# A fused attention and feed-forward kernel: keys of the first pass from transposed tokens instead of TensorE transposes

## The chip, the cores and the metric

One Trainium2 chip, eight cores, one launch. Each core owns 2048 of the 16384 tokens as queries and reads all tokens as keys and values; nothing is exchanged between cores. The metric is the device time in microseconds of the slowest core.

## What is computed

A layer on x of 16384 tokens by 1024, with weights Wq, Wk, Wv of 1024x1024 and a feed-forward part of 1024 to 4096 to 1024 with ternary weights and 8-bit activations:

```
n = layernorm(x)
q, k, v = n Wq' + bq, n Wk' + bk, n Wv' + bv
z = softmax(q k' / 32) v
x = x + layernorm(z)
x = x + layernorm(W2 q(gelu(W1 q(layernorm(x)))))     q() rounds each token to 8 bits
```

LayerNorm here is (x - mean) / sqrt(var + 1e-5), with no weights of its own. The bias bk and every term that is the same for all keys of a query drop out of the softmax.

## The kernel before, in words

The score of a query and a key is n_q (Wq' Wk) n_k plus a term of the key alone (bq Wk n_k). So the kernel forms the product M of the query and key weights once, multiplies the core's own 2048 tokens by it (query rows), and uses the normalised tokens themselves as keys and as values; Wv is applied at the end to z.

*Order of the work.* Four stretches follow each other. In the start (to about 138 us) the weights are loaded and cast, M is formed in eight PSUM banks `mb`, evicted as `m_lo` and `m_hi`, its squares are summed for a score scale, the first eight pairs of token tiles are normalised and turned, and the query rows are formed in `gb`. Then come 128 units, u = 0 to 127 (`NU`): two passes over the keys, each for 1024 of the core's queries, 64 units a pass. A pass has 16 blocks of 1024 keys (bb), a block four units, one for each pair of 128-query tiles. Last comes the feed-forward part.

*A unit.* The scores of 256 queries against 1024 keys (dimension 1024) are a 2x2 block product with seven products instead of eight (`product`, line 1007, four matmuls of 512 columns each); sums and differences of the key quarters (`key_sums`, `last_key_sum`, GpSimd, lines 519 to 534) and of the query quarters are its inputs. VectorE combines the products (`start_combine`, `end_combine`: u L1378, wb L1382, cb L1388, L1393 and L1401, maxima L1399 and L1408, nbm L1417), ScalarE takes exponentials into `pb` (L1837), TensorE turns `pb` through PSUM `tb` (L1017), ScalarE copies it to `pt` (L1766), and TensorE multiplies with the tokens `vb` (`values`, L1089) for the unit before. VectorE adds the result to `z_acc` with a rescale (L1352). The sixth product waits for u, the seventh for cb L1388.

*Token pairs in the first pass.* Tokens come in pairs p of two tiles of 128 (`pair`). SP loads pair u + 7 in unit u (`load_x`, L725), VectorE takes its statistics (`ln_tile`, L1233 to L1237; tile 0 at the start of a unit, tile 1 late in the unit before or after by its order), GpSimd forms 1/deviation and the bias (`ln_columns`, L476 to L484), and ScalarE writes the normalised fp16 tile into `vb` (`normalise`, L1676). In units 3 to 58 TensorE turns both tiles of pair u + 5 (`turn_k`, eight transposes each, L1017 with input `vb`) between the value products, ScalarE copies each to the key buffer `kb` (`turned_k`, L1774), and GpSimd forms the four differences. The last of them counts up `t_ok`; the first score product of a block waits for it. SP stores normalised tiles (`store_xn`, L733) and key pairs (`store_k`, L739), both to be loaded again in the second pass.

*What sets the order.* Each engine's instructions are written out by hand in one order, with semaphores between them; there is no planner. SP issues every DMA of the first pass, in order: in unit u it does load x of pair u + 7 (which waits for the normalising of pair u + 5, as there are two buffers), store of the normalised pair u + 5, store of key pair u + 4. A DMA whose wait is open holds up all behind it.

Of the kernel before, what the change touches and what calls it, by code (L numbers as in the profile page):

```python
# [52 lines left out]
def build_program():  # L53
    nc = bass.Bass("TRN2", target_bir_lowering=False)

    x_in = nc.dram_tensor("x_in", [S_TOT, E], F32, kind="ExternalInput").ap()
    wq_in = nc.dram_tensor("wq_in", [E, E], F32, kind="ExternalInput").ap()
# [12 lines left out]
    k_scr = nc.dram_tensor("k_scr", [64, P, 28, P], F16, kind="Internal").ap()  # L70
    gq_scr = nc.dram_tensor("gq_scr", [P, 4, 16, P], F16, kind="Internal").ap()
# [4 lines left out]
    with ExitStack() as ctx:  # L76
# [18 lines left out]
        def at(name, shape, dtype, off):  # L95
# [15 lines left out]
        R_N = region(2 * KIB)  # L111

# [17 lines left out]
              for i in range(2)]  # L130

# [64 lines left out]
        bcol = cols("bcol", [EC])  # L196
        bqs = cols("bqs", [EC])
# [75 lines left out]
        wq_ld = [sem(f"wq_ld{i}") for i in range(4)]  # L273
        wk_ld = [[sem(f"wk_ld{h}{i}") for i in range(4)] for h in range(2)]
# [26 lines left out]
        xn_st = [sem(f"xn_st{i}") for i in range(4)]  # L301
        k_st = [sem(f"k_st{i}") for i in range(8)]
# [110 lines left out]
        for u in range(NU):  # L413
            if u:
                order += [("p", u - 1, 0), ("p", u - 1, 1)]
            if 3 <= u < 59:
                order += [("k", u + 5, 0), ("k", u + 5, 1)]
# [15 lines left out]
        def m_rows(e_):  # L433
            return m_lo[:, e_, :] if e_ < 4 else m_hi[:, e_ - 4, :]

        with nc.Block() as block:
# [3 lines left out]
            def _(g):  # L440
# [29 lines left out]
                def ln_columns(lp):  # L470
# [39 lines left out]

                def key_sums(p):
# [5 lines left out]
                    else:  # L517
                        g.wait_ge(a_tb, turn["k", p, 1] + 1)
# [110 lines left out]
                for u in range(NU):  # L629
# [9 lines left out]
                    if 3 <= u < 59:  # L639
                        key_sums(u + 5)  # L640
                        last_key_sum(u + 5)
# [72 lines left out]
            def _(s):  # L714
# [21 lines left out]

                def store_k(p):
# [49 lines left out]

                for c in range(4):
                    s.dma_start(
                        out=wq_f[:, 2 * c:2 * c + 2, :],  # L790
                        in_=wq_in[2 * c * P:(2 * c + 2) * P, :].rearrange(
                            "(d p) e -> p d e", d=2)).then_inc(wq_ld[c], 16)
                    s.dma_start(
                        out=wk_f[c][:, :, 0:512],
                        in_=wk_in[2 * c * P:(2 * c + 2) * P, 0:512].rearrange(
                            "(d p) e -> p d e", d=2)).then_inc(wk_ld[0][c], 16)
                for c in range(4):
                    s.dma_start(
                        out=wk_f[c][:, :, 512:1024],
                        in_=wk_in[2 * c * P:(2 * c + 2) * P,  # L800
                                  512:1024].rearrange(
                            "(d p) e -> p d e", d=2)).then_inc(wk_ld[1][c], 16)
# [110 lines left out]
            def _(pe):  # L913
# [13 lines left out]


                for d in range(EC):
                    pe.wait_ge(wq_ct, d + 1)  # L930
                    pe.wait_ge(wk_ct, d + 1)
                    for e_ in range(EC):
                        mm = pe.matmul(mb[e_][:],  # L933
                                       wq_b[:, d, e_ * P:(e_ + 1) * P],
                                       wk_b[:, d, 0:512], start=(d == 0),
                                       stop=(d == EC - 1))
                        if d == EC - 1:
# [1034 lines left out]
```

## Time and profile before

| | us |
|---|---|
| median of three runs | 2552.7 |
| the runs | 2552.09, 2552.7, 2911.39 |
| profiled execution, its own time | 2553.01 |
| its span on the slowest core (core 1) | 2551.4 |
| spans of the eight cores | 2534.1 to 2551.4 |

The span runs from the first to the last instruction of a core; the profiled execution's own time is 1.6 us more. The granted clock of TensorE is the mean over the span, 0.991 to 0.994 of 2.4 GHz on all cores. In the views, PE is TensorE, DVE is VectorE, ACT is ScalarE, POOL is GpSimd and SP the engine that issues DMAs; a tile's name on the left of `<-` is what is written.

### The profile page before, as it was taken

To read this page: it belongs to the slowest core of one execution; us is meant where nothing else is said; L and a number is where in the kernel's file an instruction comes from. 1 tells how busy PE (TensorE), PEld (TensorE's weight loads), DVE (VectorE), ACT (ScalarE), POOL (GpSimd) and SP (SyncE) were. 2 spreads that over 40 slices of the span, in tenths; PEclk is the share of its full clock that TensorE was granted. 3 is DMA by queue.
4 is the path that set the end of the run, shared out by engine and by line. 5 is a ranking of instruction groups with operands and counts; after the bars stand their busy time and mean duration, and the time that the engine had idled before them with its cause. 6 is when DMAs were issued, how large, how long until landed. Compare 5 with 4: busy or idle time off the path is not lost.

```text
span 2551.4 us, 48120 instructions; the slowest of 8 cores (2534.1 to 2551.4 us)
## 1 busy us (share of the span) xinstructions
PE 2480.7 (97%) x14276; PEld 1233.5 (48%) x14276; DVE 1733.9 (68%) x2662; ACT 1481.7 (58%) x1931; POOL 705.0 (28%) x1309
## 2 busy tenths in 40 slices
PE   6899999999999999999999999999999799999998
PEld 2445555555555555444444444444444344444443
DVE  4457777777777777766666667888876555555653
ACT  4436666666666666345656655556653555556653
POOL 1634444444444443301111111111111122222221
PEclk9899999999999999999999999999999999999999
DMA  7525455455455454436555646766756211111000
GB/s 240 198 92 165 157 172 183 157 171 183 158 170 184 158 169 171 150 128 211 180 190 185 226 165 201 242 213 206 226 185 179 97 42 42 34 42 40 28 17 25
DMA packets 126907, 381.65 MB, mean 150 GB/s; under 512 B 18112, under 2 KB 30400, under 8 KB 126528
## 3 DMA queue, kind: packets, MB, share of 16 engines
q1 hardware_dynamic: 106528, 308.31, 36.2%
q0 software_dynamic: 20128, 70.27, 8.7%
q8 instruction: 124, 2.03, 0.3%
q14 instruction: 127, 1.04, 0.1%
HBM read 265.29 MB, written 115.34 MB: 149 GB/s over the span
## 4 chain that ended last, share of the span: by engine, by line
PE 94%; DMA 2%; DVE 1%; issue 1%; ACT 1%; SPq 1%; POOL 0%; DVEq 0%; ACTq 0%; POOLq 0%
PE Z L1089 34%; PE X L1007 30%; PE dn L1176 9%; PE up L1158 8%; PE tb L1017 8%; PE gb L981 2%; PE pj L1134 2%; DMA wk_f<-wk_in 1%; DMA zn_scr<-zn 1%; PE mb L949 1%; SPq L866 0%; PE ts L923 0%; PE mb L933 0%; DVE hmx L1539 0%; ACT vb L1676 0%
## 5 line engine op out<-in xcount | busy, mean ns | idle before, releaser
L1089 PE MATMUL Z<-vb,pt 128*128 128x512 f16 x4096 | 924.5, 379 | 0.2 <-ACT pt L1766 0.2
L1007 PE MATMUL X<-kb,qa 128*128 128x512 f16 x3584 | 839.2, 379 | 2.3 <-DVE cb L1388 1.2
L1089 PEld LDWEIGHTS Z<-vb,pt 128*128 128x128 f16 x4096 | 396.3, 98 | 457.4 <-issue 1.9
L1007 PEld LDWEIGHTS X<-kb,qa 128*128 128x128 f16 x3584 | 339.3, 98 | 369.0 <-issue 10.3
L1837 ACT ACTIVATE pb<-cb,nbm,sc 128x1024 f16<-128x1024 f32 x256 | 316.8, 1238 | 305.7 <-DVE nbm L1417 266.7
L1352 DVE SCALAR_TENSOR_TENSOR z_acc<-z_acc,alpha,Z 128x512 f32<-128x512 f32 x480 | 358.1, 746 | 120.3 <-PE Z L1089 110.9
L1766 ACT COPY pt<-tb 128x1024 f16<-128x1024 f16 x256 | 259.1, 1012 | 239.5 <-PE tb L1017 239.5
L1158 PE MATMUL up<-w,xqt 128*128 128x512 fp8e4 x1024 | 233.8, 382 | 1.8 <-ACT xqt L1793 1.6
L1176 PE MATMUL dn<-w,hqt 128*128 128x512 fp8e4 x1024 | 227.2, 380 | 0.0
L1393 DVE TENSOR_TENSOR cb<-wb,X 128x512 f32<-128x512 f32 x128 | 88.0, 687 | 157.2 <-PE X L1007 157.1
L1399 DVE TENSOR_REDUCE mxc<-cb 128x1 f32<-128x1024 f32 x128 | 156.1, 1220 | 31.8 <-DVE cb L1393 31.8
L1017 PEld LDWEIGHTS tb<-ident,pb 128*128 128x128 f16 x2048 | 135.9, 98 | 69.2 <-issue 10.9
L1017 PE MATMUL tb<-ident,pb 128*128 128x128 f16 x2048 | 156.7, 219 | 7.5 <-ACT pb L1837 4.2
L1774 ACT COPY kb<-tb 128x1024 f16<-128x1024 f16 x112 | 113.4, 1012 | 84.2 <-PE tb L1017 84.2
L1408 DVE TENSOR_REDUCE mxc<-cb 128x1 f32<-128x1024 f32 x128 | 155.1, 1211 | 0.1
L1176 PEld LDWEIGHTS dn<-w,hqt 128*128 128x128 f16 x1024 | 99.2, 98 | 114.8 <-issue 1.7
L1158 PEld LDWEIGHTS up<-w,xqt 128*128 128x128 f16 x1024 | 98.8, 99 | 114.0 <-issue 6.3
L1676 ACT ACTIVATE vb<-xst,lnb,rstd 128x1024 f16<-128x1024 f32 x128 | 151.7, 1239 | 0.0
L1810 ACT COPY p1s<-X 128x512 f32<-128x512 f32 x128 | 75.0, 586 | 83.4 <-PE X L1007 83.4
L1531 DVE SCALAR_TENSOR_TENSOR hf<-up,s,b 128x512 f32<-128x512 f32 x128 | 93.0, 748 | 41.1 <-PE up L1158 38.6
L1561 DVE SCALAR_TENSOR_TENSOR ob<-dn,s,b 128x1024 f32<-128x1024 f32 x15 | 19.3, 1284 | 148.9 <-PE dn L1176 148.9
L1382 DVE TENSOR_TENSOR wb<-u,X 128x512 f32<-128x512 f32 x128 | 88.0, 687 | 42.4 <-PE X L1007 29.7
(162 smaller groups left out, 2725.4 us busy)
## 6 DMA issues: line engine op xcount, KB each, us to landing
xst<-x_in SPq DMA_DIRECT2D x64, 1024.0 KB, 6.5
k_scr<-kb SPq DMA_DIRECT2D x64, 896.0 KB, 9.2
kb<-k_scr SPq DMA_DIRECT2D x64, 896.0 KB, 7.8
xn_scr<-vb SPq DMA_DIRECT2D x64, 512.0 KB, 7.6
vb<-xn_scr SPq DMA_DIRECT2D x32, 1024.0 KB, 7.8
wst<-w1t POOLq DMA_DIRECT2D x64, 512.0 KB, 6.4
wst<-w2t POOLq DMA_DIRECT2D x64, 512.0 KB, 5.5
w_scr<-w SPq DMA_DIRECT2D x64, 128.0 KB, 5.8
```

Of the source, the lines that this page charges most:

```text
L1007: mm = pe.matmul(bank[:], q[:, a + c, :], k[:, :, c, :], start=(first and c == 0), stop=(last and c == 3), skip_group_check=not first)
L1017: mm = pe.transpose(tb[:, c, :], tile[:, c * P:(c + 1) * P], ident[:])
L1089: mm = pe.matmul(Z[n % 3][:], pt[i][:, kt, :], vb[:, vslot(bb, kt), cs], start=(kt == 0), stop=(kt == EC - 1))
L1158: mm = pe.matmul(up[n % 3][:], xqt[t % 2][:, e_, :], w1[:, e_, j * 512:(j + 1) * 512], start=(e_ == 0), stop=(e_ == EC - 1))
L1176: mm = pe.matmul(dn[:, cs], hqt[:, c, :], w2[:, c, cs], start=(c == 0), stop=(c == HC - 1))
L1352: v.scalar_tensor_tensor(out=zs[:, cs], in0=zs[:, cs], scalar=alpha[:, u % 4, i:i + 1], in1=Z[n % 3][:], op0=ALU.mult, op1=ALU.add).then_i ...
L1399: v.reduce_max(out=mxc[:, 0:1], in_=cb[0][:], axis=AX)
L1408: done(v.reduce_max(out=mxc[:, 1:2], in_=cb[1][:], axis=AX))
L1676: a.activation(out=vb[:, lo + i, :], in_=xst[b][:, i, :], func=AF.Identity, bias=lnb[:, r, i:i + 1], scale=rstd[:, r, i:i + 1]).then_inc(a ...
L1766: a.copy(out=pt[i][:], in_=tb[:]).then_inc(a_tb, 1)
L1774: a.copy(out=kb[bb % 2][:, p % 4, 8 * i:8 * i + 8, :], in_=tb[:]).then_inc(a_tb, 1)
L1837: a.activation(out=pb[i][:], in_=cb[i][:], func=AF.Exp, bias=nbm[:, bb % 2, pr, i:i + 1], scale=sc[:], accum_out=rsum[:, u % 2, i:i + 1]). ...
```

## The change

1. The host also passes the tokens transposed: `xt_in`, for each tile [feature in chunk, chunk, token], fp32.
2. In the first pass, units 3 to 58, the keys are made from it on GpSimd: key = transposed token times 1/deviation of that token. The deviations of a pair, a column of 128 per tile, are stored to DRAM (`r_scr`) and loaded back as a row on all partitions (`rb`). The mean is not subtracted. The key turns on TensorE, their ScalarE copies and their semaphores are gone.
3. So that the mean drops out of the scores, every row of the key weights has its mean subtracted as it is cast to bf16: VectorE sums the row, ScalarE adds minus the mean in the cast.
4. The product of query and key weights is now formed by row halves: the first four row blocks over all key columns, then the other four. The query weights are loaded and cast in column halves, the key weights whole; evictions, squares and the order of the start's key turns, normalising and copies on all engines are rearranged for it.

```diff
+                def make_keys(p):
+                    bb, k = p // 4, kb[p // 4 % 2][:, p % 4]
+                    g.wait_ge(kx_ld, 48 * (p - 7))
+                    g.wait_ge(prod_mm, prod(4 * bb - 5, 4))
+                    g.wait_ge(k_st[p % 8], 16 * (p // 8))
+                    for i in range(2):
+                        g.tensor_tensor(
+                            out=k[:, 8 * i:8 * i + 8, :], in0=xt[i][:],
+                            in1=rb[:, i:i + 1, :].to_broadcast([P, EC, P]),
+                            op=ALU.mult).then_inc(g_kx, 1)
...
                 def ln_columns(lp):
+                    if lp >= 10:
+                        g.wait_ge(r_st, 32 * (lp - 9))
...
+                def store_r(p):
+                    s.wait_ge(g_ln, p + 1)
+                    for i in range(2):
+                        s.dma_start(
+                            out=r_scr[p, i].rearrange("(t o) -> t o", o=1),
+                            in_=rstd[:, p % 2, i:i + 1]).then_inc(r_st, 16)
+                def load_r(p):
+                    s.wait_ge(r_st, 32 * (p - 7))
+                    s.wait_ge(g_kx, 2 * (p - 8))
+                    s.dma_start(out=rb[:], in_=r_scr[p].partition_broadcast(P)
+                                ).then_inc(kx_ld, 16)
+                def load_xt(p, i):
+                    if p == 8:
+                        s.wait_ge(d_sq, 8)
+                    else:
+                        s.wait_ge(g_kx, 2 * (p - 9) + i + 1)
+                    s.dma_start(out=xt[i][:], in_=xt_in[pair(p)[i]]
+                                ).then_inc(kx_ld, 16)
...
                 for u in range(NU):
                     if 3 <= u < 59:
+                        store_r(u + 5)
+                        load_xt(u + 5, 0)
+                        load_r(u + 5)
+                        load_xt(u + 5, 1)
                         if 10 <= u + 7 < 64:
                             load_x(u + 7)
                         store_xn(u + 5)
...
-                    if 3 <= u < 59:
-                        turn_k(u + 5, 0)
...
-                    if 3 <= u < 59:
-                        turn_k(u + 5, 1)
...
+                def key_mean(d):
+                    v.wait_ge(wk_ld[d // 2], 16)
+                    done(v.reduce_sum(out=ksum[:, d:d + 1],
+                                      in_=wk_f[d // 2][:, d % 2, :], axis=AX))
+                    v.tensor_scalar(out=knm[:, d:d + 1],
+                                    in0=ksum[:, d:d + 1], scalar1=-1.0 / E,
+                                    scalar2=None, op0=ALU.mult
+                                    ).then_inc(d_km, 1)
...
+                def cast_k(d):
+                    a.wait_ge(wk_ld[d // 2], 16)
+                    a.wait_ge(d_km, d + 1)
+                    a.activation(out=wk_b[:, d, :],
+                                 in_=wk_f[d // 2][:, d % 2, :],
+                                 func=AF.Identity, bias=knm[:, d:d + 1]
+                                 ).then_inc(wk_ct, 1)
...
-                def turned_k(p, i):
-                    a.copy(out=kb[bb % 2][:, p % 4, 8 * i:8 * i + 8, :],
-                           in_=tb[:]).then_inc(a_tb, 1)
```

In GpSimd's order `make_keys(u + 5)` stands in unit u after `ln_columns(u + 6)` and before `key_sums(u + 5)`. There are two buffers for transposed tiles, one for each tile of a pair, and one for the rows of deviations.

## Rows read from the trace of the kernel before

**Rows 1.** The page's busy time, share and instructions by engine.

```profile
PE 2480.7 (97%) x14276; PEld 1233.5 (48%) x14276; DVE 1733.9 (68%) x2662; ACT 1481.7 (58%) x1931; POOL 705.0 (28%) x1309
```

**Rows 2.** The chain that ended last, share of the span by engine.

```profile
PE 94%; DMA 2%; DVE 1%; issue 1%; ACT 1%; SPq 1%; POOL 0%; DVEq 0%; ACTq 0%; POOLq 0%
```

**Rows 3.** Windows: stretch, its us, busy us by engine, PEclk, DMA share, GB/s.

```profile
0.00:40.00 40.00, 18.88 (x65) 7.07 (x65) 8.85 (x15) 8.92 (x15) 5.60 (x21) 0.96 0.87 253
400.00:600.00 200.00, 200.00 (x1254) 103.98 (x1253) 157.18 (x245) 136.19 (x177) 88.17 (x151) 1.00 0.52 166
614.00:617.00 3.00, 3.00 (x17) 1.36 (x15) 2.79 (x5) 1.66 (x2) 0.19 (x1) 1.00 0.71 193
1400.00:1600.00 200.00, 200.00 (x1094) 97.37 (x1093) 139.47 (x202) 114.33 (x180) 27.06 (x73) 1.00 0.59 202
```

**Rows 4.** Timeline of one first-pass unit: start, us, engine, line, operation.

```profile
604.88 1.89 PE L1007 MATMUL X<-kb,qa 128*128 128x512 f16 x8
...
607.17 1.16 POOL L519 TENSOR_TENSOR kb<-kb 128x512 f16<-128x512 f16 x1
...
609.23 2.75 PE L1007 MATMUL X<-kb,qa 128*128 128x512 f16 x12
609.41 0.69 DVE L1388 TENSOR_TENSOR cb<-wb,X 128x512 f32<-128x512 f32 x1 [0.24 <-DVE wb L1382]
...
613.47 0.37 SPq L725 DMA_DIRECT2D xst<-x_in  x1
613.54 0.61 PE L1017 MATMUL tb<-ident,vb 128*128 128x128 f16 x8
...
615.93 0.22 DVE L1417 SCALAR_TENSOR_TENSOR nbm<-mxc,nsc,nbm 128x2 f32<-128x2 f32 x1
...
619.62 1.89 PE L1007 MATMUL X<-kb,qa 128*128 128x512 f16 x8
```

**Rows 5.** Timeline of one second-pass unit on PE, its two ends.

```profile
1308.50 1.89 PE L1007 MATMUL X<-kb,qa 128*128 128x512 f16 x8
...
1322.34 1.89 PE L1007 MATMUL X<-kb,qa 128*128 128x512 f16 x8
```

**Rows 6.** Groups by shape: the key turns on PE and ScalarE.

```profile
L1017 PE MATMUL tb<-ident,vb 128*128 128x128 f16 x896 | 68.3, 219 | 0.0
...
L1774 ACT COPY kb<-tb 128x1024 f16<-128x1024 f16 x112 | 113.4, 1012 | 84.2 <-PE tb L1017 84.2
```

**Rows 7.** Timeline, VectorE: statistics of the next pair's first tile.

```profile
620.80 0.69 DVE L1233 BATCH_NORM_STATS2 bst<-xst 128x6 f32<-128x512 f32 x1
```

**Rows 8.** Timeline around a late cb in the second pass.

```profile
1078.39 0.69 DVE L1388 TENSOR_TENSOR cb<-wb,X 128x512 f32<-128x512 f32 x1 [0.24 <-DVE wb L1382]
...
1079.22 1.02 PE L1007 MATMUL X<-kb,qa 128*128 128x512 f16 x4 [0.77 <-DVE cb L1388]
```

**Rows 9.** Groups by shape: GpSimd's nearest operation.

```profile
L685 POOL TENSOR_TENSOR x<-zb,xr 128x1024 f32<-128x1024 f32 x16 | 37.5, 2345 | 47.8 <-ACT zb L1850 47.8
```

**Rows 10.** Timeline: operations of VectorE and GpSimd that meet.

```profile
61.13 0.68 DVE L1257 SCALAR_TENSOR_TENSOR sq_d<-m_hi 128x512 bf16<-128x512 bf16 x1
61.23 0.65 POOL L484 TENSOR_TENSOR lnb<-nmean,rstd 128x2 f32<-128x2 f32 x1
...
1075.57 1.12 DVE L1367 TENSOR_SCALAR zn<-z_acc,linv 128x1024 f16<-128x1024 f32 x1 [0.24 <-DVE z_acc L1352]
...
1076.29 1.42 POOL L556 TENSOR_TENSOR qa<-qa 128x512 f16<-128x512 f16 x1
```

**Rows 11.** DMA issues: count, KB each, median us to landing.

```profile
xst<-x_in SPq DMA_DIRECT2D x64, 1024.0 KB, 6.5
k_scr<-kb SPq DMA_DIRECT2D x64, 896.0 KB, 9.2
...
bqc<-bq_in POOLq DMA_DIRECT2D x8, 0.5 KB, 9.7
```

**Rows 12.** Timeline of the start: casts of the last key weights.

```profile
32.37 1.14 ACT L1645 CAST wk_b<-wk_f 128x512 bf16<-128x512 f32 x2 [4.49 <-DMA wk_f<-wk_in]
```

More of the change, by code:

```diff
@@ L130, in build_program @@
               for i in range(2)]
+        xt = [at("xt0", [P, EC, P], F32, R_T), at("xt1", [P, EC, P], F32, R_G)]
+        rb = at("rb", [P, 2, P], F32, R_N)
         wst = [at(f"wst{i}", [P, E], F32, R_X + (4 + 4 * i) * KIB)
@@ L196, in build_program @@
         bcol = cols("bcol", [EC])
+        ksum = cols("ksum", [EC])
+        knm = cols("knm", [EC])
         bqs = cols("bqs", [EC])
@@ L272, in build_program @@
         bqc_ld = sem("bqc_ld")
-        wq_ld = [sem(f"wq_ld{i}") for i in range(4)]
-        wk_ld = [[sem(f"wk_ld{h}{i}") for i in range(4)] for h in range(2)]
+        wq_ld = [[sem(f"wq_ld{h}{i}") for i in range(4)] for h in range(2)]
+        wk_ld = [sem(f"wk_ld{i}") for i in range(4)]
+        d_km = sem("d_km")
         wq_ct = sem("wq_ct")
@@ L926, in own_keys @@
                     mm.then_inc(t0_mm, 1)
[L929 to L937, printed above, removed]
-                            mm.then_inc(m_mm, 1)
@@ L960, in _ @@
+                product_rows(0, range(8), True)
+                product_rows(1, range(4), True)
+                for n in range(4, 8):
+                    product_rows(1, [n], False)
                 pe.wait_ge(g_bq, 1)
-                pe.wait_ge(m_cpa, 8)
+                pe.wait_ge(m_cpd, 7)
                 for c in range(EC):
                     for d in range(EC):
-                        mm = pe.matmul(gb[3][:, c:c + 1],
+                        mm = pe.matmul(gb[0][:, c:c + 1],
                                        wk_b[:, d, c * P:(c + 1) * P],
@@ L985, in query_rows @@
                     mm.then_inc(gt_mm, 1)
-                for n in range(2, 6):
+                pe.wait_ge(g_id, 2)
+                pe.wait_ge(m_cpd, 6)
+                pe.wait_ge(m_cpa, 6)
+                for n in range(6):
                     own_keys(n)
@@ L1286, in query_rows @@
                         op1=ALU.add).then_inc(gt_d, 1)
[L1288 to L1289 removed]
+                for d in range(0, EC, 2):
+                    cast_q(0, d)
+                    cast_q(0, d + 1)
+                    key_mean(d)
+                    key_mean(d + 1)
                 for n in range(0, EC, 2):
                     m_evict(0, n)
[L1292 to L1294 removed]
+                for d in range(4):
+                    cast_q(1, d)
+                m_squares(0, 0)
+                m_squares(0, 2)
+                for d in range(4, EC):
+                    cast_q(1, d)
+                m_squares(0, 4)
+                m_squares(0, 6)
                 m_evict(1, 0)
+                m_evict(1, 2)
                 ln_pair(0)
[L1297 removed]
+                m_evict(1, 4)
                 ln_pair(1)
[L1299 removed]
+                m_evict(1, 6)
                 ln_pair(2)
                 own_keys(0)
[L1302 removed]
+                v.wait_ge(d_sq, 4)
+                m_squares(1, 0)
+                m_squares(1, 2)
                 ln_pair(3)
+                m_squares(1, 4)
+                m_squares(1, 6)
                 own_keys(2)
[L1305 to L1306 removed]
                 v.wait_ge(bq_mm, 1)
[L1308 removed]
+                v.tensor_copy(out=bcol[:], in_=gb[0][:, 0:EC]
                               ).then_inc(bq_cp, 1)
```

166 lines of the change are left out of this document (71 added, 95 removed).

## The prediction

> **What bounds the kernel now.** I read the page's busy line first [rows 1]: TensorE is busy 97% of the span. The chain that ended last says the same from the other end: 94% of it is PE [rows 2]. So time goes only where TensorE's own work or its waits change. Then the windows [rows 3]: in the first pass (400 to 600 us) and in the second (1400 to 1600) PE is busy the whole window at a granted clock of 1.00, which is the upper level of 2.4 GHz, while VectorE has 79% and 70%, ScalarE 68% and 57%. The reader is to see that idle time of the other engines costs nothing there, and that removing PE work from the first pass shortens it, as long as the others keep up.
>
> Then one unit of the first pass in the timeline [rows 4]: scores of 256 queries against 1024 keys, the values of the unit before, and two key turns. Its first product starts at 604.88, the next unit's at 619.62: 14.74 us. In the second pass the same two starts are 1308.50 and 1322.34 [rows 5]: 13.84 us. The difference is 0.90 us, and it is the 16 transposes of the keys, in two turns (one starts at 613.54): 0.45 us each.
>
> **The change, part by part.**
>
> *Removed: the key turns.* 896 transposes (their group is in [rows 6]; its mean of 219 ns is latency, as they are pipelined) in 112 turns by 0.45 us: 50.4 us of PE, or 56 units by 0.90. All of it lies on the chain. With them go 112 ScalarE copies of 1.01 us [rows 6]; ScalarE is no bound, so I count them at nothing. They did sit between the two exponentials, so the second one comes earlier, which nobody waits for.
>
> *What is late next.* VectorE. Its order in a unit is: second maximum, nbm at 615.93, the values of half 0,1, those of 1,0 as soon as PE has them, then the statistics of a token tile, values 1,1, statistics of the next pair's first tile (620.80), then u [rows 4, 7]. PE gains 0.45 us in each turn, but VectorE follows only the first (its start on values 1,0); from there to u it is a chain of its own. So PE gains 0.45 on it. The slack there: the seventh product needs cb L1388. In the unit shown cb ends at 610.10, and PE reaches the product at 609.23 plus 8 matmuls of 0.216, that is 610.96; a late cb released PE 0.14 us after its end in another unit, where PE stood 0.77 us for it [rows 8]. Slack now 0.72, afterwards 0.27 us. Enough, if nothing else is late.
>
> *Added on GpSimd: the products.* Two multiplies of 128x1024 (fp32 by fp32, fp16 out). Not in the trace; the nearest rows are the fp32 sum of 128x1024 at 2.34 us [rows 9] and the fp16 differences of 128x512 at 1.16 us, or 2.3 for 1024 [rows 4]. From below I take 1.15 (were only one input to cost), from above 4.7 (twice the row, were the repeated operand slow); I use 2.34, the row of the same size and types. GpSimd's work per unit is 88.17 us over 13.6 units = 6.5 us [rows 3], and becomes 11.2 of 13.84. Its order: the LayerNorm columns, then the key work from 607.17, four differences to 612.04 [rows 4], then sums of the next unit and dnb. With the 0.45 us by which VectorE's statistics fall back against PE, the products run from 607.6 to 612.3 and the four differences to 617.2. The unit two later, whose first product may need these keys, starts at 619.62 less 0.90 = 618.7: 1.5 us of cover. dnb moves to about 617.5, while alpha, which reads it, runs on ScalarE behind the fifth product of the next unit, which starts at 609.23 plus a unit: covered.
>
> *A port.* Where VectorE and GpSimd meet, the trace has rows [rows 10]. At 1075.57 a VectorE tensor_scalar from SBUF ran 1.12 us, and the GpSimd sum begun under it at 1076.29 took 1.42 instead of 1.15. At 61.13 a VectorE op with two SBUF inputs ran, and a GpSimd op of 128x2 took 0.65 us. nbm L1417 also has two SBUF inputs; GpSimd is idle at it today, and it takes 0.22 [rows 4]. After the change GpSimd is between its third and fourth difference at 615.9, so nbm waits from 0 to 1.15 us for one. Behind it on VectorE stands a value sum; up to its next wait on PE there is about 0.5 us of room, and 0.27 behind. Cost to PE: 0 to 0.38 us per unit; I take 0, since VectorE then reaches u no later than the loads let it (below).
> The Trainium skill, "SBUF — State Buffer", section "SBUF: two separate sides", calls this an exclusive lock, held for the whole instruction, between a GpSimd op and a VectorE op with two SBUF inputs or in a two-port mode. By that rule nbm may stand behind a 2.34 us product if the phases fall so, which would be an estimated 1.6 us per unit at worst; the rows above agree with the rule.
>
> *Added on the queues, per unit.* Three loads and two stores: xt 2 by 512 KB, rb 128 KB, r twice 0.5 KB. Bytes per unit go from 2.49 MB [rows 11] to 3.67 MB. SP issues in order: store r, load xt0 (behind the first product of the pair before), load rb and xt1 (behind the second), then load x, store xn, store keys. Each waits in SP's queue for the one ahead. At the rate of today's burst (2.49 MB from the first data at about 614.7 to the landing of the key store, issued 1 us after x and 9.2 us on its way, 623.7: 276 GB/s) 3.67 MB take 13.3 of 13.84 us: the queue is nearly always full. Bounds: at the 253 GB/s of the first 40 us [rows 3] it takes 14.5 us; by the busy share (0.52 of 14.74 us for 2.49 MB, 7.7 us) it is 11.3 us, and costs nothing.
> So what hid the x load hides it no more. x is issued at 613.47 and lands 6.5 us later, 619.97 [rows 4, 11]; VectorE takes it at 620.80: 0.83 us of room, 0.4 afterwards (620.35). After the change rb and xt1 are issued at 612.4 and 612.9, straight ahead of x: 0.13 + 0.52 + 1.05 MB plus the 0.4 MB of xn that is through by then, 2.1 MB at 276 GB/s from 613.6 is 621.2. x is 0.95 us late (0.1 for the wake-up). Lower end 620.0 (xt1 costs x nothing), upper end 622.3 (0.65 MB at the 193 GB/s of the first three us of the burst [rows 3], less the head start of 1.1 us).
> A stall s of PE on cb moves the next need for x back by s as well. So s = (lateness - s) - 0.27, or s = (0.95 - 0.27) / 2 = 0.34 us per unit; 0 at the lower end, 0.9 at the upper one. 56 units by 0.34 = 19 us.
>
> *Added round trip of r.* The stores write 128 single values each; the nearest row, loads of 0.5 KB, landed after 9.7 us among the weight loads [rows 11], the 896 KB key store after 9.2. At 9.7 us r would come 5 us late, which is the slow case; alone on the queue it would not. Store r is issued when the columns are ready (607.6), load rb after the second product (612.3): 4.7 us for a store that stands behind the key store in the queue. That one is now issued at 617.2 of the unit before; 3.15 MB from 613.6 at 276 GB/s end at 625.0, less 13.84 = 611.2. It just fits: I count 0, and it is where the slow case starts. The LayerNorm columns, with all of GpSimd's key work behind them, also wait for the r store of two pairs before; that is a unit old and costs nothing.
>
> *The start.* Key weights now need a mean first: after the last chunk (32.37 [rows 12]) a reduce of 1.2 (as the maxima of 1024), a small op, a whole-row cast, twice the length of today's half row of 0.57, and again 1.6 us for the second row block: the first half of the product ends 2 to 3.5 us later. The second half loses its slow ScalarE casts and the two key turns inside it, about as much. The query rows start behind copies of keys whose ScalarE order is mixed anew. I take 0, bounds -3 and +3 us.
>
> *Sum* against the profiled execution (2553.0 us, its span 2551.4 and 1.6 around it): 2553.0 - 50.4 + 19 + 0 = 2521.6, say 2522 us. The median of the runs is 2552.7, 0.3 less; I leave that out.
>
> **The rivals.**
> *Nothing is late.* The transposes go and xt1 costs x under 0.3 us. For it: DMA is only 52% busy in the first pass [rows 3], and the new loads spread over the idle part. Against it: x is issued just behind xt1. 2553.0 - 50.4 = 2503 us, with the start's bound 2500 to 2506; 2% begin at 2501.6.
> *The queue is the bound, slower than before.* One mechanism: SP's queue is in order, and load x stands behind load rb, which waits for r, which lands behind the key store. At 253 GB/s the key store ends at 613.6 + 12.5 = 626.1, r lands near 626.8 instead of by 626.2, rb, xt1 and x all start 0.6 us later, and x comes at 613.6 + 8.3 + 0.6 = 622.5; with what is left over from xt0 in front of it, 1 us more, 623.5. Then s = (3.25 - 0.27) / 2 = 1.5 us, over the 0.90 saved: 56 by 0.6 = +34, 2587 us. It decides from x landing past 622.3, that is 8.8 us after its issue time of today in the unit. A multiply of over 3 us makes the same, as SP then issues rb and xt1 late. For it: 13.3 of 13.84 us of queue. Against it: the second pass moves 202 GB/s with PE never idle [rows 3], and much of the added load falls in a part of the unit with no traffic today.
> The Trainium skill, "DMA: Bandwidth & Descriptors", section "Where 436 GB/s comes from", puts a core's share of HBM near 358 GB/s; as an estimate from it 3.67 MB take 10.3 us and this rival would not come. No stretch shown here sustains that rate.
> *The port.* nbm stands a whole difference or product behind GpSimd: 1.15 or 2.34 us less the 0.77 of room: 0.38 to 1.57 us of PE per unit, 2524 to 2591 us. Half way between the two waits, less likely the higher it goes, I put 0.67: 2540 us. It is nearer to the row of a difference. For it: the lengthened rows; against it: at 615.9 GpSimd is just between two operations.
>
> **How the numbers follow.** Forecast (2522) 0.48, nothing late (2503) 0.22, port (2540) 0.10, queue (2587) 0.20. The forecast's own range is 2508 to 2538, from s of 0.1 to 0.6. The range 2502 to 2580 leaves out the lower end of the full gain and the upper half of the queue's case, under 2 in 10. A measurement of this kernel tells about 2% from no change: below 2501.6 or above 2603.8. Faster by over 2%: the case in which nothing is late stands 1 us above that edge, so half of it, 0.11, and 0.03 for a start that gains more under the forecast. Slower by over 2% needs s above 1.8 us: half of the queue's case, 0.10. Within: 0.76.
>
> **What would show it.** Units of the first pass at 14.2 us between first products (13.84 if nothing is late, above 14.74 if the queue binds). PE idle before X L1007 released by VectorE's cb, some 0.3 us each. VectorE waiting on a DMA of xst, which it never did; x landing 7.7 us after issue. GpSimd products of 2.3 us, GpSimd near 11 us per unit. nbm sometimes above 0.22 us. DMA share of the first pass from 0.52 to over 0.8. Second pass unchanged at 13.84. I am wrong if GpSimd or PE waits for key sums, if the products are far from 2.3 us, or if the time moves outside the first pass.

## The result and the profile after

The changed kernel takes 3375.3 us (median of 4 runs, 3350.9 to 3508.3), the kernel before 2565.5 beside it (2552.1 to 2911.4). The ratio is 1.317, 95% interval 1.311 to 1.324. The prediction was 2522 us with a range to 2580: wrong in sign, and by 850 us. In some runs the cores of one die show a lower clock; medians contain such runs, ratios leave them out. The profiled execution took 3350.9 us.

The page of the changed kernel, its busy line and the chain by engine and line (before: [rows 1, 2]):

```profile
PE 2555.7 (76%) x13380; PEld 1197.2 (36%) x13380; DVE 1754.1 (52%) x2686; ACT 1367.5 (41%) x1811; POOL 967.2 (29%) x1421
...
PE 46%; DMA 37%; SPq 12%; issue 2%; DVE 2%; ACT 1%; POOL 1%; DVEq 0%; ACTq 0%; POOLq 0%
DMA r_scr<-rstd 35%; PE Z L1147 14%; PE X L1069 12%; PE dn L1230 6%; PE up L1212 6%; SPq L768 5%; PE tb L1079 3%; SPq L798 2%; PE gb L1039 2%; PE pj L1188 1%; SPq L775 1%; SPq L760 1%; SPq L793 1%; DMA zn_scr<-zn 1%; DMA wk_f<-wk_in 1%
```

TensorE went from 97% to 76%, and 35% of the span is one transfer that moves 1 KB for each pair of token tiles: the store of 1/deviation. The windows, first pass and second pass (before: [rows 3]):

```profile
400.00:600.00 200.00, 112.39 (x532) 48.94 (x532) 82.36 (x126) 56.09 (x77) 75.00 (x91) 0.78 0.76 120
...
2210.00:2400.00 190.00, 190.00 (x1037) 92.34 (x1035) 132.78 (x192) 109.12 (x172) 25.37 (x68) 1.00 0.58 193
```

All the time is in the first pass. There PE is busy 112 of 200 us, at a granted clock of 0.78, between its two levels of 1.2 and 2.4 GHz, where it was 1.00. The DMA engines look busier than before (0.76 against 0.52) and move less (120 GB/s against 166): high share with low rate is the sign to see. The second pass is as it was.

The waits of the changed kernel say in which order it goes wrong: engine, line and releaser, us, times, longest.

```profile
DVE bst L1287 <- DMA xst<-x_in: 780.6, 54, 22.6
PE X L1069 <- DVE u L1449: 708.1, 55, 21.3
POOL kb L540 <- DMA xt<-xt_in: 575.9, 56, 15.4
...
SPq L780 <- DMA r_scr<-rstd: 849.8, 55, 21.2
```

Once in each pair, SP stands on the store for 15.5 us (849.8 / 55), and all loads behind it in its queue stand too. One unit in the timeline, SP first:

```profile
705.72 0.32 SPq L784 DMA_DIRECT2D rb<-r_scr  x1
706.13 0.38 SPq L793 DMA_DIRECT2D xt<-xt_in  x1
706.61 0.38 SPq L760 DMA_DIRECT2D xst<-x_in  x1
707.08 7.08 SPq L768 DMA_DIRECT2D xn_scr<-vb  x1
714.25 1.19 SPq L798 DMA_DIRECT2D k_scr<-kb  x1
715.53 1.43 SPq L775 DMA_DIRECT2D r_scr<-rstd  x2
722.11 0.33 SPq L793 DMA_DIRECT2D xt<-xt_in  x1
733.88 0.32 SPq L784 DMA_DIRECT2D rb<-r_scr  x1
```

then VectorE and PE in the same unit:

```profile
722.52 0.69 DVE L1287 BATCH_NORM_STATS2 bst<-xst 128x6 f32<-128x512 f32 x1 [13.58 <-DMA xst<-x_in]
...
724.08 0.69 DVE L1449 TENSOR_TENSOR u<-p1s,X 128x512 f32<-128x512 f32 x1
```

```profile
724.91 3.65 PE L1069 MATMUL X<-kb,qa 128*128 128x512 f16 x8 [12.31 <-DVE u L1449]
```

The load of x, issued at 706.61 behind the load of rb, is taken at 722.52, almost 16 us later (6.5 to its landing before [rows 11]). VectorE stands 13.58 us for it, u follows, and PE 12.31 us idle behind u. After the idle its 8 products take 3.65 us where they took 1.89 [rows 4].
SP issues the row load (L784) at 705.72 and 733.88: a unit of 28.2 us.

What the queues do meanwhile is in the DMA view of that stretch, 40 equal slices of 0.78 us from 705 to 736: busy tenths, GB/s, packets.

```profile
DMA  0008057895331237999999999996963922100004
GB/s 0 0 0 7 1 15 7 9 16 5 5 5 25 95 124 167 375 354 367 334 416 423 394 389 374 197 133 88 90 63 106 111 5 16 5 11 5 0 0 7
DMA packets 1415, 3.68 MB, mean 119 GB/s; under 512 B 386, under 2 KB 519, under 8 KB 1415
```

The same view of the kernel before, 705 to 735:

```profile
DMA  9979999610000000568999799993000000003689
GB/s 306 229 194 396 425 445 452 258 57 29 0 0 0 0 11 0 60 104 191 279 306 251 276 399 479 403 430 143 11 22 0 0 0 0 0 0 44 158 240 355
```

Before, the queues are mostly idle or move 200 to 480 GB/s. After, there is a third condition: from 707 to 714 it moves 1 to 16 GB/s with work waiting. The packets of that stretch are those of the row load: 45 of 1 KB, with a median of 1.04 us each. This core's own stores are not among them: they had landed before 705.72, since the row load waits for them. A second slow stretch, from 724 on, holds 263 of the 386 packets of 4 bytes, so the next stores run in it. The order in one unit therefore doesn't tell by itself who slows whom. Where the stores come for the first time it is plainer. They are issued into a queue that moves nothing, and the load of the row, which waits for them, comes 8.2 us after their issue (a landing takes 2.5 us where the values lie apart, below):

```profile
170.09 0.79 SPq L775 DMA_DIRECT2D r_scr<-rstd  x2
170.97 0.38 SPq L793 DMA_DIRECT2D xt<-xt_in  x1
178.31 0.32 SPq L784 DMA_DIRECT2D rb<-r_scr  x1
178.72 0.38 SPq L793 DMA_DIRECT2D xt<-xt_in  x1
```

```profile
165.00:170.00 5.00, 5.00 (x31) 2.50 (x29) 4.26 (x8) 3.23 (x6) 1.26 (x5) 1.00 0.00 0
...
182.00:187.00 5.00, 3.34 (x22) 1.54 (x20) 0.60 (x2) 0.59 (x1) 1.27 (x4) 1.00 0.49 19
```

The windows show no traffic (share 0.00) before them, and 19 GB/s a dozen us after them, again when the core's own stores have landed (before 178.31).

### The profile page after: what moved, and what is told of

It reads as the page before. It is cut to its first block, busy times and chain, and to the rows that moved or that the text cites. A ratio compares the mean times of both kernels' runs of the same rounds, so it can differ in the third digit from the quotient of the medians.

```text
span 3349.3 us, 46600 instructions; the slowest of 8 cores (3333.2 to 3349.3 us)
## 1 busy us (share of the span) xinstructions
PE 2555.7 (76%) x13380; PEld 1197.2 (36%) x13380; DVE 1754.1 (52%) x2686; ACT 1367.5 (41%) x1811; POOL 967.2 (29%) x1421
## 4 chain that ended last, share of the span: by engine, by line
PE 46%; DMA 37%; SPq 12%; issue 2%; DVE 2%; ACT 1%; POOL 1%; DVEq 0%; ACTq 0%; POOLq 0%
DMA r_scr<-rstd 35%; PE Z L1147 14%; PE X L1069 12%; PE dn L1230 6%; PE up L1212 6%; SPq L768 5%; PE tb L1079 3%; SPq L798 2%; PE gb L1039 2%; PE pj L1188 1%; SPq L775 1%; SPq L760 1%; SPq L793 1%; DMA zn_scr<-zn 1%; DMA wk_f<-wk_in 1%
## 5 line engine op out<-in xcount | busy, mean ns | idle before, releaser
L1069 PE MATMUL X<-kb,qa 128*128 128x512 f16 x3584 | 945.3, 409 | 724.2 <-DVE u L1449 708.1
L1147 PEld LDWEIGHTS Z<-vb,pt 128*128 128x128 f16 x4096 | 410.8, 100 | 519.5 <-issue 65.0
L1287 DVE BATCH_NORM_STATS2 bst<-xst 128x6 f32<-128x512 f32 x128 | 87.9, 687 | 780.6 <-DMA xst<-x_in 780.6
L540 POOL TENSOR_TENSOR kb<-xt,rb 128x1024 f16<-128x1024 f32 x112 | 260.0, 2342 | 575.9 <-DMA xt<-xt_in 575.9
L603 POOL DMA_DIRECT2D wst<-w2t x64 | 39.1, 611 | 281.4 <-ACT wst L1813 128.3
L700 POOL TENSOR_SCALAR f_ve<-f_mv 128x1 f32<-128x1 f32 x48 | 9.1, 190 | 383.0 <-DVE f_mv L1551 371.2
```

Of the source, the lines that this page charges most:

```text
L540: g.tensor_tensor(out=k[:, 8 * i:8 * i + 8, :], in0=xt[i][:], in1=rb[:, i:i + 1, :].to_broadcast([P, EC, P]), op=ALU.mult).then_inc(g_kx, 1)
L1069: mm = pe.matmul(bank[:], q[:, a + c, :], k[:, :, c, :], start=(first and c == 0), stop=(last and c == 3), skip_group_check=not first)
L1147: mm = pe.matmul(Z[n % 3][:], pt[i][:, kt, :], vb[:, vslot(bb, kt), cs], start=(kt == 0), stop=(kt == EC - 1))
```

## The experiments

The measure used beside the time is the length of a first-pass unit: the starts of u (L1378 before, L1449 after, 128 on each core), from the 6th to the 56th, divided by 50, and the mean of the 8 cores. It is worked out from the traces. A kernel for which no ratio or range is given was run once:

```
kernel                                unit us    profiled run us
before                                14.74      2553.0
changed                               29.10      3350.9
row load from 128 addresses           27.50      3279.8
row stored once, loaded each pair     15.64      2624.1
row stored and loaded once            14.41      2560.9
before, with the stores               19.61      2868.5
stores 512 bytes apart                14.59      2543.6
stores 64 bytes apart                 14.64      2550.3
one store of 8-byte values            23.42      3033.4
row made on TensorE                   14.35      2533.1
the same, x load ahead                14.36      2532.0
the same, row stored in one write     14.33      2530.4
x loads cut to an eighth              14.01      2531.9
the new start alone                   14.74      2554.8
```

29.10 - 14.74 over 56 units is 804 us, and the profiled executions differ by 798: nothing else has to be explained.

**Who is it: the load of the row, or its store?** First the load, which reads one KB 128 times. Left out here: the products are scaled with token values, not with 1/deviation.

```diff
-                    s.dma_start(out=rb[:], in_=r_scr[p].partition_broadcast(P)
+                    s.dma_start(out=rb[:], in_=xt_in[pair(p)[0], :, 0:2, :]
```

> Change undone in one place: the 128 KB load that brings the deviation rows to all partitions reads 128 different addresses (1 KB of each partition's row of the transposed tokens) instead of the same 1 KB 128 times; its waits, its size and the store of r stay. The keys are then scaled by token values, not by 1/deviation. Theory A (the repeated address): in the changed kernel the 128 packets of that load ran from about 707 to 717 us, 10 us a unit, ahead of the xt and x loads; at another address they take under 1 us, a unit falls from 28.2 to about 19 us and the time to about 2820 us (2760 to 2880). Theory B (only the store of r and its round trip): unchanged, 3350 us. Theory C (too many bytes on the queue): unchanged within 2%, 3290 to 3410 us.

Measured 3279.8 us, 71 less than the changed kernel in its profiled execution, where a repeated address as the cause would have given 500 less. It isn't the main cause.

Then the store for the first pair only (all pairs are scaled with that pair's row), with the load from the one place in each pair:

```diff
-                        store_r(u + 5)
+                        if u == 3:
+                            store_r(8)
...
-                    s.wait_ge(r_st, 32 * (p - 7))
+                    s.wait_ge(r_st, 32)
```

> The store of r and the wait for it are made for the first pair only; every pair still loads the row, 128 times from the same 1 KB, and all pairs are scaled by the deviations of that first pair. Theory B (a store of 2 x 128 values of 4 bytes lands some 7 us after its packets, and the row load waits for it): those 7 us and the order behind the key store go; what is left is a queue of 10 us for the row load and 11 us for the rest, a unit of about 21 us, and about 2900 us (2840 to 2960). Theory A alone (only the repeated address costs): 3350 us. Theory C: 3290 to 3410 us.

Measured 2624.1 us: 727 us less than the changed kernel, and below all three ranges that were expected. The store is what costs, 13.5 us in each unit (29.10 - 15.64). And the load too, for this one:

```diff
-                        load_r(u + 5)
+                        if u == 3:
+                            load_r(8)
```

> Rows of deviations stored and loaded once, for the first pair; all pairs are scaled by it. The transposed tokens (2 x 512 KB a unit) and both products stay. This is the rest of my prediction, without r. Theories A and B together: PE almost fills the first pass again. The start of the changed kernel reached its first score product 10 us earlier (127.7 against 137.7), so nothing late gives 2553 - 50 - 10 = 2493 us; with x late by as much as predicted (0.34 us a unit of stall) 2512 us. Theory C (1 MB more a unit is too much for the queue): above 2600 us.

Measured 2556.8 us (ratio 0.9995, 0.9959 to 1.0031), well above the 2493 to 2512 that were expected: some 17 us of it are the one pair of stores left, below, and the rest is the late x, at the end of this section. The load costs (15.64 - 14.41) by 56 = 69 us, against 63 by the profiled executions (2624.1 - 2560.9). The one pair of stores left can be seen too. On PE in that kernel:

```profile
188.01 1.03 PE L1071 MATMUL X<-kb,qa 128*128 128x512 f16 x4
204.72 3.41 PE L1071 MATMUL X<-kb,qa 128*128 128x512 f16 x8 [15.67 <-DVE u L1451]
```

That unit takes 31.3 us on this core and 32.3 on core 4, the others 14.4: one pair of stores, 17 us. So the queue need not be loaded by earlier stores for it to happen. Here too the slow stretch outlasts the core's own stores: SP issues the row load, which waits for them, at 181.55, and from there to 192 the core moves 19 GB/s, from 193 to 203 then 226.

**The stores alone, in the kernel before.** Two stores of 128 single values for each pair, read by nobody; only the LayerNorm columns wait for those of two pairs before.

```diff
+                    for i in range(2):
+                        s.dma_start(
+                            out=r_scr[p, i].rearrange("(t o) -> t o", o=1),
+                            in_=rstd[:, p % 2, i:i + 1]).then_inc(r_st, 16)
```

> The disputed cost by itself: the kernel before, complete and with its key turns, plus the two stores of 128 deviations of 4 bytes in units 3 to 58, which nobody reads (only the columns two pairs later wait for them, as in the changed kernel). Theory S (small stores slow every transfer for some 13 us a unit, since storing once instead of 56 times took 727 us off): DMA work of 9 us a unit becomes 20 to 22 us, more than the 14.74 us of a unit, and the time is 2850 to 3050 us. Rival R (only the round trip that the row load waits for costs): nothing waits here, 2550 to 2570 us.

Measured 2876.4 us (2868.5 to 2997.4), where the kernel before took 2556.5. The three runs lie far apart, so the size is rough, but the sign is not: on each of the 8 cores the unit is 18.3 to 20.8 us, where it was 14.74, and the second pass is as before (13.90). The window 600 to 800 shows the same sign, here with the old key turns:

```profile
600.00:800.00 200.00, 152.16 (x862) 72.50 (x861) 108.26 (x169) 92.96 (x121) 60.48 (x105) 0.89 0.97 118
```

The stores alone cost some 4.9 us per unit. In the changed kernel they cost 13.5. There SP waits for their landing with the loads behind; that this wait makes the difference is argued, not tried.

**What about the stores costs?** Their values lie beside each other, 128 by 4 bytes. The first experiment again, with each value in a place of its own, 512 bytes apart:

```diff
-    r_scr = nc.dram_tensor("r_scr", [64, 2, P], F32, kind="Internal").ap()
+    r_scr = nc.dram_tensor("r_scr", [64, 2, P, P], F32,
+                           kind="Internal").ap()
...
-                            out=r_scr[p, i].rearrange("(t o) -> t o", o=1),
+                            out=r_scr[p, i, :, 0:1],
...
```

> As e1_spread_rows (rows read from 128 addresses of the transposed tokens, after the store of r has landed), with the 4-byte values stored 512 bytes apart instead of side by side; the same number of writes of the same size. If the writes cost so much because they fall into one small piece of memory one after another: most of the 12.7 us a unit goes, 2560 to 2700 us. If every small write costs the same wherever it goes: as e1, 3280 us (3200 to 3360).

Measured 2543.6 us, where the adjacent values took 3279.8: 736 us less with the same number of stores, writes and bytes, and the same waits. Where the values lie in memory is all that differs between the two kernels, so their lying beside each other is what costs. The DMA issues of this kernel, and the window 600 to 800:

```profile
rb<-xt_in SPq DMA_DIRECT2D x56, 128.0 KB, 3.8
r_scr<-rstd SPq DMA_DIRECT2D x112, 0.5 KB, 2.5
```

```profile
600.00:800.00 200.00, 193.45 (x1054) 92.37 (x1052) 164.37 (x250) 111.80 (x154) 149.89 (x177) 1.00 0.79 252
```

The stores land after 2.5 us and the load of the row, 128 KB from distinct addresses, after 3.8.
How far apart must they be? With 64 bytes, the tensor's last dimension 16 in place of P:

> As the run with the 4-byte values 512 bytes apart (2543.6 us), but 64 bytes apart, so that the 128 values of a store lie in 8 KB and not in 64 KB. If the writes disturb each other within a piece of memory of 64 bytes or less, this takes 2540 to 2570 us. If the piece is larger (512 bytes, eight values to each), the time stands between 2560 us and the 3279.8 us of the adjacent values; if the piece is several KB, near 3280 us.

Measured 2550.3 us in the profiled run (the other took 2787.1), the stores landing after 3.3 us. The unit is 14.64 against 14.59. So 64 bytes of distance are enough to lose nearly the whole cost; less wasn't tried. How large the piece of memory is in which writes disturb each other doesn't follow from it. If it were 512 bytes, it would hold 8 of these values in place of 128, and by that share 46 of the 736 us would be left (an estimate); 6.7 are, but the landing is 0.8 us later, and some of that may hide where nothing waits.

```profile
r_scr<-rstd SPq DMA_DIRECT2D x112, 0.5 KB, 3.3
```

Is it the number of writes or of bytes? The changed kernel, complete, with one store of 128 times 8 bytes in place of two of 128 times 4:

```diff
-                    for i in range(2):
-                        s.dma_start(
-                            out=r_scr[p, i].rearrange("(t o) -> t o", o=1),
-                            in_=rstd[:, p % 2, i:i + 1]).then_inc(r_st, 16)
+                    s.dma_start(out=r_scr[p], in_=rstd[:, p % 2, :]
+                                ).then_inc(r_st, 16)
```

> The changed kernel, complete, with both tiles' deviations stored by one DMA of 128 writes of 8 bytes instead of two of 128 writes of 4 bytes; the row is loaded as 128 times 1 KB as before and read with a stride of two. If the cost goes by the number of writes: half of 12.7 us a unit goes, 2950 to 3050 us. If it goes by the bytes or by the piece of memory: 3300 to 3400 us. A product slowed by the stride would show in GpSimd's rows, 2.34 us before.

Measured 3033.4 us. With half the writes and the same bytes the unit stands 7.8 us above that without stores (23.42 - 15.64), where it stood 13.5: it goes roughly by the number of writes. (The number of DMAs is halved too; 112 of them with the values apart cost next to nothing, above.) The store still lands late:

```profile
r_scr<-rstd SPq DMA_DIRECT2D x56, 1.0 KB, 15.9
```

**The change without its transport.** A complete kernel in which ScalarE scales an identity with 1/deviation (2 by 0.39 us per pair) and TensorE multiplies it by ones, so that every partition holds the row; ScalarE copies it out. No store or load of r.

```diff
+                        mm = pe.matmul(mb[7][:, i * P:(i + 1) * P], ones_h[:],
+                                       dg[:, i, :], start=True, stop=True)
...
+                        a.activation(out=dg[:, i, :], in_=ident[:],
+                                     func=AF.Identity,
+                                     scale=rstd[:, p % 2, i:i + 1]
+                                     ).then_inc(a_dg, 1)
...
+                    a.copy(out=rb[:], in_=mb[7][:, 0:2 * P].rearrange(
+                        "p (i t) -> p i t", i=2)).then_inc(a_tb, 1)
```

> The complete computation with the rows made on the chip: ScalarE writes the unit matrix scaled by 1/deviation (fp16) for each tile, TensorE multiplies a matrix of ones with it (2 matmuls of 128 columns a unit into the bank of tb), ScalarE copies the result to the rows; no store and no load of r. If r's way through DRAM was the whole loss: as e3 plus 0.11 to 0.15 us of PE a unit, 6 to 8 us, so 2500 to 2520 us, 1.3 to 2.1% faster than before. If ScalarE's 1.0 us more a unit or the order of the turns stops PE: above 2530 us. Theory C: above 2600 us.

Measured 2548.2 us (ratio 0.9935, 0.9889 to 0.9981; lowest run 2533.0, which is near the profiled one). The gain is there, and smaller than expected.

With the x load ahead of the second load of xt:

```diff
+                        if 10 <= u + 7 < 64:
+                            load_x(u + 7)
                         load_xt(u + 5, 1)
-                        if 10 <= u + 7 < 64:
-                            load_x(u + 7)
```

> e5_rows_on_pe with one line moved: SP issues the load of x ahead of the load of the second transposed tile, not behind it. Theory L (my predicted stall: x lands late because 0.5 MB stands ahead of it, and VectorE's cb then holds PE): VectorE's wait on x goes and a unit falls by 0.2 to 0.4 us, 10 to 20 us less than e5, about 2515 us. Rival N (nbm behind a GpSimd difference is what makes VectorE late): within 5 us of e5.

Measured 2531.5 us (2527.8 to 2532.0; ratio 0.9902, 0.9884 to 0.992). By the medians that is 17 us less, by the lowest runs 5, and the unit didn't move (14.35 and 14.36), so the order of these two loads does nothing that the unit shows. What waits has only changed: GpSimd now stands 21.0 us for xt between 250 and 950 us of core 1, where it didn't with the other order. This complete kernel is about 1% faster than the one before.

To it the row was added as a store in one write, 1 KB from one partition, to the same place:

```diff
+                    s.dma_start(out=r_scr[p].rearrange("(o i) t -> o i t", o=1),
+                                in_=rb[0:1]).then_inc(r_st, 16)
```

> The kernel that makes the rows on TensorE and issues the x load early (2531.5 us), and besides it stores the finished row of each pair, 1 KB from one partition, to the place that the changed kernel stores it, in one write of neighbouring bytes; nobody reads it. If it is the many small writes beside each other that cost, one write of the same bytes costs nothing: 2527 to 2537 us. If it is the place or the number of bytes in it, or a store as such, some 13 us for each pair come back, above 3000 us.

Measured 2529.5 us (ratio 0.9901, 0.988 to 0.9922). The same bytes in the same place cost nothing in one write.

**What holds the rest back.** The last cut: x loads of an eighth of their bytes, from the 13th pair on (statistics, values and what follows from them then rest on stale columns).

```diff
+                    w = E if p < 12 else P
                     s.dma_start(
-                        out=xst[i][:],
+                        out=xst[i][:, :, 0:w],
```

> The kernel that makes the rows on TensorE and issues the x load early, with the x loads of the first pass cut to an eighth of their bytes (128 of 1024 columns) from the thirteenth pair of token tiles on; the rest of a tile keeps what lay there. If the late x load is what holds PE in the first pass, the unit falls from 14.36 to about 14.0 us (13.84 and two small matmuls), the time by 15 to 20 us, to 2511 to 2517. If it is nbm, held by GpSimd, and VectorE's own chain behind it, the unit stays at 14.3 us and the time within 5 us of 2531.5.

Measured 2520.8 us (ratio 0.9855, 0.9801 to 0.9909; three runs of four from 2508.5 to 2531.9, the fourth 2588.4). The windows 600 to 800 of both kernels, the one with whole loads first:

```profile
600.00:800.00 200.00, 195.17 (x1085) 94.50 (x1083) 165.70 (x251) 125.56 (x196) 152.67 (x181) 1.00 0.76 247
```

```profile
600.00:800.00 200.00, 200.00 (x1116) 98.26 (x1115) 167.02 (x259) 127.94 (x201) 158.46 (x188) 1.00 0.58 189
```

PE has no idle time left, and the unit is 13.96 or 13.97 us on six cores. It is 14.14 and 14.15 on the two others, which set the 2531.9 us of the profiled execution; the six end after 2494 to 2508. But the cut moved two things at once: nbm, too, goes from a mean of 596 ns to 315, between 250 and 950 us:

```profile
L1487 DVE SCALAR_TENSOR_TENSOR nbm<-mxc,nsc,nbm 128x2 f32<-128x2 f32 x49 | 29.2, 596 | 5.1
```

```profile
L1488 DVE SCALAR_TENSOR_TENSOR nbm<-mxc,nsc,nbm 128x2 f32<-128x2 f32 x50 | 15.8, 315 | 5.2
```

Which of the two held PE is in the trace with whole loads, in the same stretch of core 1:

```profile
DVE bst L1286 <- DMA xst<-x_in: 23.8, 26, 1.7
PE X L1058 <- DVE cb L1458: 14.2, 24, 1.0
```

Sorted by unit over the 8 cores (47 units each, from the 8th start of u on): in 226 units VectorE stands over 0.05 us before the statistics, and in 185 of these PE is idle around the last products that follow. In the other 150 units nbm takes 588 ns in the mean and up to 1.2 us, and PE is idle in none of them. So it is the late x that holds PE. nbm is lengthened where GpSimd works beside it, as the port rival had it (0.22 before, 0.32 still here), but that alone takes nothing from PE.

**The new start alone**, with the old key turns:

```diff
-                        store_r(u + 5)
-                        load_xt(u + 5, 0)
-                        load_r(u + 5)
-                        load_xt(u + 5, 1)
...
+                    if 3 <= u < 59:
+                        turn_k(u + 5, 0)
```

> The new start (query-key product by row halves, key weight rows of mean zero) with the old way to make the keys: turned on TensorE, copied out by ScalarE, no transposed tokens, no row of 1/deviation. In the profile of the changed kernel the first score product began at 127.68 us, where it began at 137.73 before, so the start is worth 10 us if nothing gives it back: 2541 to 2547 us where the kernel before takes 2555. The rival is the prediction's own value for the start, 0 with 3 to either side (2552 to 2558): the 10 us would then be met again by a later wait, such as the ring of key tiles. The first-pass unit is that of the kernel before, 14.7 us, in both.

The ratio is 1.0003 (0.9988 to 1.0018): nothing. The 10 us that were expected were a mistake of reading: core 1's first score product is late in the kernel before and early in the changed one. Over the 8 cores it starts from 127.9 to 137.7 us before (mean 133.0), and from 129.8 to 134.4 with the new start (mean 131.9).

## Why the prediction was wrong

**The step that failed** is "Added round trip of r: I count 0". It sized the store by the bytes that stand ahead of it in the queue, put its landing at 611.2, ahead of the load at 612.3, and so took the slow case to begin only with a full queue. Measured: with nothing in the queue the load could be issued 8.2 us after the stores, in the steady state SP stood 15.5 us for them once per pair, and the other transfers of the core crawled. The price is 13.5 us per unit, 56 units, for which the sum had 0. The nearest row was in the text, a load of 128 pieces landing after 9.7 us [rows 11], with the words that at this value r would come 5 us late; it was put aside as due to the weight loads around it. Taken as the upper bound it would at least have widened the range. The true price lies beyond it, and no row of before shows 128 small writes side by side.

**The queue rival** named the right place (SP in order, the load of x behind that of the row, behind the landing of r, and u last) with 34 us for it. The waits in the trace are those, in that order. Why r lands late is another matter: the rival had it wait behind the key store at 253 GB/s and be 0.6 us late; what came was a wait of 15.5, from writes that lie side by side. So the rival's path was right and its cause wasn't.

**The load of the row**, counted as 0.13 MB in the queue, failed as well, by less: it costs 1.2 us per unit (69 us) as 128 reads of one KB, where 128 distinct addresses land after 3.8 us, and that kernel's unit, with its distant stores, is within 0.2 us of the one with no load of the row (14.59 and 14.41).

**Key turns, 50.4 us.** With neither store nor load nor late x the unit is 13.97, 0.77 below the 14.74. The 0.13 over the 13.84 [rows 5] is about what the two matmuls that make the row should take (2 by 128 columns, where 16 of such a size took 0.90). So the 0.90 is there to be had.

**x late, 19 us.** The mechanism was right, and the size of s, 0.34 us per unit, is right or too small, by the kernel that one takes. Where the row is made on TensorE, cutting the x loads gives back 0.35 us of the unit (14.36 to 14.01). Where it is stored and loaded once, the unit is 14.41, 0.57 above 13.84: 32 us and not 19. What makes these two differ wasn't looked for. It is also not a stall of the same length in each unit, as the formula for s had it: many units have none, others up to 1 us and more. Two terms of it can be seen on core 1 between 250 and 950 us (49 units), in the kernel with the row stored and loaded once:

```profile
DVE bst L1289 <- DMA xst<-x_in: 19.8, 23, 1.9
...
PE X L1071 <- DVE cb L1461: 13.5, 23, 0.8
```

VectorE's wait for x and PE's for cb came as foreseen, and x lands after 7.7 us (median), the value that the prediction named. Without the transport of r the forecast would so have been 2553.0 - 50.4 + 32 = 2534.6 at the larger s, and 2522 at its own. The kernel with rows made on TensorE took 2533.1 in its profiled execution, with 0.13 by 56 = 7 us for making the row in it.

**The port.** nbm rose from 0.22 us to means of 0.44 to 0.60 on core 1, inside the bounds of 0 to 1.15 for its wait. Its cost to PE was taken at 0, and the units without a late x bear that out.

**The products on GpSimd** were put at 2.34 us from the fp32 sum [rows 9]:

```profile
L540 POOL TENSOR_TENSOR kb<-xt,rb 128x1024 f16<-128x1024 f32 x112 | 260.0, 2342 | 575.9 <-DMA xt<-xt_in 575.9
```

**The start** at 0, bounds of 3 us: it was 0.

**Size and place.** The Trainium skill, "DMA: Bandwidth & Descriptors", section "Specifications", asks for transfers of 512 B or more, since below that the DMA reads, modifies and writes. By the size alone the three forms of the store would cost the same. The runs show otherwise: writes of 4 bytes 64 or 512 bytes apart cost next to nothing (2550.3 and 2543.6 us), those side by side 736 us more. What the DMA does with a short write can't be seen in the trace.

## What to carry to other kernels

A column of one value per partition must not go to memory as it is: 128 neighbouring writes of 4 bytes, made here by all eight cores, hold up all transfers of the core, 17 us for one pair of such stores. Turn it into a row on the chip (an identity scaled by it, times ones), or give each value 64 bytes of its own. And where a new DMA differs from every row of the profile in the size or the layout of its pieces, its price is unknown, not its bytes over the bandwidth: the range must reach to what it costs if all that stands behind it in its queue waits.

## What the runs showed of the hardware

A slow store doesn't show in its own records. In the changed kernel, between 705 and 736 us on core 1, 95% of the packets of 4 bytes are recorded with 9 ns; the packets of others stretch. The median and the 95th percentile of the time that the packets took, worked out from the trace (the distant stores over 700 to 760 us):

```
packets of               1024 B         4096 B          7168 B
changed kernel           59, 2839 ns    159, 1049 ns    272, 986 ns
stores 512 bytes apart   46, 275 ns     159, 682 ns     272, 272 ns
```

The 35% that the chain gives to "DMA r_scr<-rstd" is therefore time from issue to landing, not time in which packets of that store ran.

Whether a core's crawl comes from its own stores or also from those of the other seven, which run the same program, wasn't told apart. Two readings above bear on it: the crawl goes on for 8 to 10 us after the core's own stores have landed (to 714 for stores landed before 705.72, to 192 for stores landed before 181.55). That fits the other cores' stores, and it fits memory being busy with the core's own after it has reported them. What it is in memory that orders such writes stays open too.

Two things were small beside it: 128 reads of the same KB cost 1.2 us per unit more than none, and the DMA queue of the kernel before moves up to 479 GB/s in a slice of 0.75 us, so the 276 GB/s that the prediction took as its rate is a mean over a burst with gaps.
